# A vision tower's head: sliced first loads that TensorE follows, and the class query on another PSUM bank

## What was changed

SyncE first issues, for each of the 4 blocks of 128 inputs, the slice of the convolution weights and the slice of patch group 0, with a semaphore for each pair; then the two rests, patch group 1, and only then the vectors and the other weights. TensorE computes groups 0 and 1 together (`conv_first`), block by block, in banks 0 and 1. The weight means and bias rows follow groups 2 to 4 in place of 0 to 2. The statistics and the query of the class token use bank 7 in place of 2 and 3; the query is multiplied inside `window_kv` and `window_kv` no longer waits for `gq_used`. ScalarE no longer waits for `w_first_in` before its first eviction, and does the class token's rstd after the second eviction of `window_kv`.

```diff
@@ -316,14 +316,17 @@
                 load(x_main[g % XRING], a["x_main"][g], f"x_in{g % XRING}")
                 load(x_rest[g % XRING][0:K_REST, :], a["x_rest"][g], f"x_in{g % XRING}")
 
-            load(w_conv, a["w_conv"], "w_conv_in")
-            load(w_convr[0:K_REST, :], a["w_convr"], "w_conv_in")
-            load_x(0)
+            for k in range(4):
+                load(w_conv[:, k, :], a["w_conv"][:, k, :], f"first_in{k}")
+                load(x_main[0][:, k, :], a["x_main"][0][:, k, :], f"first_in{k}")
+            load(w_convr[0:K_REST, :], a["w_convr"], "x_in0")
+            load(x_rest[0][0:K_REST, :], a["x_rest"][0], "x_in0")
+            load_x(1)
             load(vec[:, :], a["vec"], "w_first_in")
             load(ident[:, :], a["ident"], "w_first_in")
             load(w_kv, a["la_wkv"], "w_first_in")
             load(w_lq, a["la_wq"], "w_first_in")
-            for g in range(1, XRING):
+            for g in range(2, XRING):
                 load_x(g)
             load(wtok[:, 0:512], a["la_proj_w"], "w_tok_in")
             load(wtok[:, 512:1024], a["mod_w"], "w_tok_in")
@@ -409,10 +412,22 @@
                 last.then_inc(sem("q_brow"), 1)
 
 
-            def conv(i, beside=None):
-
-
-                for g in range(2 * NCG):
+            def conv_first():
+
+                for kk in range(4):
+                    pe.wait_ge(sem(f"first_in{kk}"), 32)
+                    for m in range(2):
+                        mm(ps[:, m, 0:CONV_N], w_conv[:, kk, m * P:(m + 1) * P], x_main[0][:, kk, :],
+                           start=(kk == 0), stop=False)
+                pe.wait_ge(sem("x_in0"), 32)
+                for m in range(2):
+                    mm(ps[:, m, 0:CONV_N], w_convr[0:K_REST, m * P:(m + 1) * P], x_rest[0][0:K_REST, :],
+                       start=False, stop=True).then_inc(sem("conv_ready"), 1)
+
+            def conv(i, beside=None, first=0):
+
+
+                for g in range(first, 2 * NCG):
                     c, m = g // 2, g % 2
                     r = (NCG * i + c) % XRING
                     if m == 0:
@@ -552,7 +567,7 @@
             def class_stats():
                 pe.wait_ge(sem("cls_cols"), 1)
                 for k in range(2):
-                    last = mm(ps[:, 2, 0:2], avg[:, :], small[:, 2 * k:2 * k + 2], start=(k == 0), stop=(k == 1))
+                    last = mm(ps[:, 7, 0:2], avg[:, :], small[:, 2 * k:2 * k + 2], start=(k == 0), stop=(k == 1))
                 last.then_inc(sem("cls_stat"), 1)
 
             def class_query():
@@ -560,7 +575,7 @@
                 pe.wait_ge(sem("w_tok_in"), 80)
                 for q in range(4):
                     for k in range(2):
-                        last = mm(ps[32 * q:32 * q + 32, 3, 0:QC], small[:, 16 + 64 * k:16 + 64 * k + 32],
+                        last = mm(ps[32 * q:32 * q + 32, 7, 0:QC], small[:, 16 + 64 * k:16 + 64 * k + 32],
                                   w_gq[:, k, q, :], start=(k == 0), stop=(k == 1))
                 last.then_inc(sem("gq_ready"), 1)
 
@@ -858,11 +873,10 @@
                     last.then_inc(sem("fc2_ready"), 1)
 
 
-            pe.wait_ge(sem("w_conv_in"), 32)
-
             pe.wait_ge(sem("bank_filled"), 1)
-            conv(0, {0: weight_means, 1: kv_bias, 2: q_bias, 3: class_stats, 5: class_query})
-            window_kv(0, [("w_kv_ready", 1), ("gq_used", 1)])
+            conv_first()
+            conv(0, {2: weight_means, 3: kv_bias, 4: q_bias, 5: class_stats}, first=2)
+            window_kv(0, [("w_kv_ready", 1)], {6: class_query})
             for i in range(1, 4):
                 conv(i)
                 window_kv(i)
@@ -1257,9 +1271,8 @@
 
 
             ln_exp_table()
-            act.wait_ge(sem("w_first_in"), 64)
-            conv_evac(0, {4: class_norm})
-            kv_evac(0)
+            conv_evac(0)
+            kv_evac(0, {1: class_norm})
             for i in range(1, 4):
                 conv_evac(i)
                 kv_evac(i)
@@ -1569,7 +1582,7 @@
                                            ALU.mult)
                 last.then_inc(sem("cls_cols"), 1)
                 dve.wait_ge(sem("cls_stat"), 1)
-                link(V.tensor_copy(small[:, 6:8], ps[:, 2, 0:2]))
+                link(V.tensor_copy(small[:, 6:8], ps[:, 7, 0:2]))
                 link(V.tensor_tensor(small[:, 5:6], small[:, 6:7], small[:, 6:7], ALU.mult))
                 link(V.tensor_tensor(small[:, 8:9], small[:, 7:8], small[:, 5:6], ALU.subtract))
                 V.tensor_scalar(small[:, 8:9], small[:, 8:9], 0.0, EPS_LN, ALU.max, ALU.add).then_inc(sem("cls_var"), 1)
@@ -1585,7 +1598,7 @@
                                            float(C), ALU.mult, ALU.mult)
                 last.then_inc(sem("cls_bcast"), 1)
                 dve.wait_ge(sem("gq_ready"), 1)
-                V.tensor_copy(gq, ps[:, 3, 0:QC]).then_inc(sem("gq_used"), 1)
+                V.tensor_copy(gq, ps[:, 7, 0:QC]).then_inc(sem("gq_used"), 1)
                 dve.wait_ge(sem("gq_used"), 1)
                 link(V.tensor_tensor(small[:, 4:6], vec[:, VCOL["class_emb"]:VCOL["class_emb"] + 2],
                                      vec[:, VCOL["ga_proj_b"]:VCOL["ga_proj_b"] + 2], ALU.add))
```

## What the kernel has to compute

```python
# x: (64, 3, 168, 168) f32; conv_w: (256, 3, 14, 14), stride 14
pe = jax.lax.conv_general_dilated(pixel_values, conv_w, (14, 14), 'VALID', ...)   # 12 x 12 patches, 588 -> 256
red = grid.mean(axis=(3, 5)) ...                # mean of each 3 x 3 window, 16 windows an image
win = grid.transpose(...).reshape(b, 16, 9, 256)
q  = _ln(red, la_ln_q_g, la_ln_q_b) @ la_wq
kv = _ln(win, la_ln_kv_g, la_ln_kv_b) @ la_wkv
# softmax attention of each window's query over its 9 patches, projection: local_out
gq = (_ln(class_emb, ga_ln_q_g, ga_ln_q_b) @ ga_wq)   # the class query, the same for all images
# class attention over the 16 windows, mod_w, then on 17 tokens an image:
h = tok(x)
h = h + attn0(_layernorm(h))
h = h + moe(_layernorm(h))        # shared-key attention and 8 experts, top 2
h = h + retention(_layernorm(h))
h = h + ternary_mlp(_layernorm(h))
```

## Baseline

| | before |
|---|---|
| median of 3 runs | 914.62 us (912.88 to 920.13) |
| the profiled execution | 922.75 us, span 920.9 us |
| mean granted TensorE clock in it | 0.954 |
| busy: TensorE / VectorE / ScalarE / GpSimd | 838.5 / 484.4 / 268.1 / 152.6 us |
| share of the span | 91% / 53% / 29% / 17% |

### Its profile

The page is one execution under the profiler, slowest core; times in us unless marked ns, Lnnn a source line. Parts: engine busy times, 40 slices in busy tenths (PEclk is TensorE's granted clock), DMA queues, the critical chain, the costliest instruction groups (busy, mean ns, idle before and its releaser), DMA issues. The chain is left out here.

```text
span 920.9 us, 13337 instructions
## 1 busy us (share of the span) xinstructions
PE 838.5 (91%) x5580; PEld 631.2 (69%) x5580; DVE 484.4 (53%) x795; ACT 268.1 (29%) x580; POOL 152.6 (17%) x164
## 2 busy tenths in 40 slices
PE   6999999989999899687889989896868999999988
PEld 3677677678566567576657868765656888767766
DVE  2242633633899989856607987773262111565220
ACT  1233233243433233244341121222422111313331
POOL 0315044040024406000002322100000222100000
PEclk9999999999999999798898999898779999999999
DMA  9512213210121100090102000000002002000000
GB/s 311 178 41 79 89 32 117 74 45 2 41 79 35 44 1 0 1 354 20 58 29 94 0 1 1 1 0 2 1 1 98 1 1 92 0 1 1 13 13 25
DMA packets 13237, 45.52 MB, mean 49 GB/s; under 512 B 2617, under 2 KB 5669, under 8 KB 12281
## 3 DMA queue, kind: packets, MB, share of 16 engines
q1 hardware_dynamic: 12408, 44.63, 13.5%
q0 software_dynamic: 768, 0.04, 0.4%
HBM read 43.48 MB, written 1.15 MB: 48 GB/s over the span
## 5 line engine op out<-in xcount | busy, mean ns | idle before, releaser
L699 PE MATMUL ps<-yT,arena 128*128 128x272 f32 x576 | 146.9, 399 | 11.2 <-DVE arena L1949 9.1
L423 PE MATMUL ps<-arena 128*128 128x384 f32 x384 | 134.5, 493 | 9.1 <-DMA arena<-x_rest_dram 9.1
L699 PEld LDWEIGHTS ps<-yT,arena 128*128 128x128 f32 x576 | 110.6, 193 | 36.4 <-issue 9.1
L450 PE MATMUL ps<-arena 128*128 128x257 f32 x576 | 130.9, 385 | 4.4 <-ACT arena L1001 3.4
L450 PEld LDWEIGHTS ps<-arena 128*128 128x128 f32 x576 | 109.1, 191 | 27.4 <-ACT arena L1001 8.8
L423 PEld LDWEIGHTS ps<-arena 128*128 128x128 f32 x384 | 73.6, 192 | 58.9 <-issue 11.3
L1391 POOL TENSOR_TENSOR arena<-arena 128x272 f32<-128x272 f32 x64 | 51.3, 803 | 376.7 <-ACT arena L1197 366.5
L1949 DVE TENSOR_TENSOR arena<-arena,ps 128x272 f32<-128x272 f32 x72 | 31.3, 436 | 125.0 <-POOL arena L1391 76.4
L725 PE MATMUL ps<-arena 128*128 128x272 f32 x288 | 79.5, 401 | 1.6 <-DVE arena L1949 1.5
L1197 ACT ACTIVATE arena<-ps 128x272 f32<-128x272 f32 x72 | 28.3, 397 | 163.9 <-PE ps L699 163.9
L1001 ACT ACTIVATE arena<-ps 128x514 f32<-128x514 f32 x72 | 43.1, 600 | 89.4 <-PE ps L450 84.0
(11 more groups left out here) (284 smaller groups left out, 1195.1 us busy)
## 6 DMA issues: line engine op xcount, KB each, us to landing
arena<-x_main_dram SPq DMA_DIRECT2D x24, 768.0 KB
arena<-experts_dram SPq DMA_DIRECT2D x9, 768.0 KB, 11.9
arena<-weights_scratch SPq DMA_DIRECT2D x4, 1088.0 KB, 7.6
arena<-x_rest_dram SPq DMA_DIRECT2D x24, 114.0 KB
arena<-w_dram SPq DMA_DIRECT2D x2, 1024.0 KB, 6.5
out_dram<-hT SPq DMA_DIRECT2D x4, 272.0 KB, 2.8
wattn<-attn_qkvg_dram SPq DMA_DIRECT2D x1, 1024.0 KB, 9.8
wtok<-l_qkv_dram SPq DMA_DIRECT2D x1, 768.0 KB
```

The lines of the kernel that those rows point to most:

```text
L423: mm(ps[:, g % 2, 0:CONV_N], w_conv[:, kk, m * P:(m + 1) * P], x_main[r][:, kk, :], start=(kk == 0), stop=False)
L450: last = mm(ps[:, b + s, 0:KVN], patch_emb[:, kk, j * P:(j + 1) * P], w_kvc[:, kk, s, 0:KVN], start=(kk == 0), stop=(kk == 1))
L699: last = mm(ps[:, 2 + 2 * (n % 2) + w, 0:CH], w_exp[:, e, w, k, h * P:(h + 1) * P], yT[:, k, cols(s, c)], start=(k == 0), stop=(k == 1))
```

## A guess before measuring

TensorE was taken as the limit of the first 38 us. From 914.6 us, 3.1 for the earlier start and 0.4 for the class query were subtracted, giving 911.1 us, range 907.5 to 915.0.

## On the chip

New time over old: 0.995, so faster.

The changed kernel takes 913.68 us (median of 20 runs, 909.1 to 917.64), the kernel before 917.72 us (20 runs, 912.78 to 922.54): ratio 0.995, 95% interval 0.993 to 0.997. The gain is about 4 us. One of the later executions of the kernel before, beside the experiments, took 1,460.37 us at a granted clock of 0.556; the ratios leave it out. The profiled execution of the changed kernel has a span of 907.8 us at a mean granted clock of 0.962, that of before 920.9 us at 0.954.

What follows compares the result with a forecast made beforehand.

Steps and rivals of the forecast that it cites:

- The cause: Start of the kernel: slices let TensorE begin when the first 320 KB pair lands, near 5.0 us instead of 9.08.
- The step that failed: First loads: the old start needs 1,470 KB, 1.5 MB are moved by about 7 us, landing trails by about 2 us.
- The slow spell: TensorE's first 5.3 us of work run at half speed, again after the early start, ending at 10.3 us.
- The new wait ahead of group 2: Group 2 reuses bank 0 with nothing filling the gap; two evictions of 0.49 us put its start at 15.1 us.
- The other weights: They land some 2.3 us later, scaled by about 15.5, still ahead of the means behind group 2 at 18.5.
- That the slices do not starve TensorE: First groups: slices come every 1.2 us and each takes TensorE 2.6 us, so it does not run short.
- The class query: Ahead of the window products, the wait for VectorE's copy of it, 0.4 us between 37.3 and 37.73, goes.
- Rigid shift: Everything behind the first 38 us should move earlier unchanged, as no stage waits on a fixed time.
- The clock: Granted clock, 0.90 in 300 to 400 us: another such 100 us stretch would cost some 8 us, about 919 us.

## Afterwards

### Why the prediction was right, and where it was not

The prediction, 911.1 us from 914.6, a gain of 3.5 us within 907.5 to 915.0, held in size: 913.68 from 917.72, a gain of 4.0 us. The main cause is that TensorE starts earlier (3.90 instead of 9.08 us) on a part of the kernel where it is the limit, and that what is left of this behind the first products, 4.3 us, is kept to the end. The part of the change that brings it is mostly another than was forecast: TensorE no longer waits for the two small loads of the last 76 inputs.

That the sum came so near is in part luck. The first two groups were through 1.7 us earlier than forecast (12.57 instead of 14.3), and two waits that were not in the sum, for the patches of the next group and for the scaled weights, took 1.1 and 0.3 us back; and the 914.6 us from which it was counted was the median of three runs, where twenty gave 917.72.

- **The cause.** It was argued that the slices bring TensorE's start forward, from 9.08 to about 5.0 us. In the changed kernel two waits are gone at once: the one for whole loads, and the one for the two small loads of the last 76 of the 588 inputs, which now are waited for only ahead of their own matmul. The second carries the gain. With whole loads and no wait for the small ones TensorE starts at 6.17 us, and VectorE's first instruction on the window products comes at 51.93 us, against 51.43 in the changed kernel and 55.72 before. With that one wait put back TensorE starts at 8.88 and the instruction comes at 55.06. So the wait for the small loads is worth 3.1 us and the slices 0.5 us; with the slow spell at the start taken as equally long in all three, 2.7 and 0.9 us (an estimate). In the kernel before, putting the small loads behind the two main ones and waiting for them only ahead of their own matmul brought the instruction from 55.72 to 53.69, and the time down by 2.1 us at equal clock (about 1.1 to either side). The new order of the loads is a condition: where the weights' small load stood ahead of the patches' main load, the last packet of the latter ended at 8.42 us, and at 5.78 in the new order.
- **The step that failed** is the reading of 9.08 us as the time for 1,470 KB to land, with 2 us of lag behind the bytes. Placed ahead of the small loads, 1,280 KB in two whole loads land at 6.17 us; only the patches' small load takes until about 9. Nor do the bytes come in the order of the queue: of the 1.5 MB moved by 7 us some belonged to the next loads (the first packet of the key and value weights starts at 6.00), while 16 of the 128 packets of the patches' main load were still to end. From a load's last packet to the trace's last report of its landing it was 0.95 us for the patches' small load, and 0.4 us for the main one with the small loads behind it, not 2. The first pair of slices, put at 5.0, landed at 3.90.
- **The slow spell** was expected to last 5.3 us again. The first 16 records took 7.21 us, with the slow ones up to 7.88 us, 4.0 us from the start. No run shows what sets it: it was 3.1 to 5.9 us in the eight profiled kernels.
- **The new wait ahead of group 2** was put on ScalarE's evictions, with a start at 15.1 us. It is there, but the bank was free at 12.82, 0.25 us behind the last matmul of both groups, and the patches of the next column group held TensorE until 13.90. The start came 1.2 us earlier than forecast, and the release from elsewhere. Here too the small load of 76 rows was last (13.86), with the main one in by 12.13; to wait for it only ahead of its own matmul would let this group start at 12.82 (an estimate; no run shows it).
- **The other weights** were to land 2.3 us later; they landed 4.8 us later (16.04 instead of 11.25). 1.1 us of that is due to the slices: with whole loads in the same order they are in at 14.97. The other 3.7 us came with the second patch group put ahead of them. VectorE had them scaled at 17.48, and the means, forecast to start at 18.5 with 3 us in hand, started at 17.53 with none.
- **That the slices do not starve TensorE** held: 16 records took 7.21 us with slices and 6.80 to 7.22 without. But of the 2.27 us by which the slices bring the start forward, 0.4 went in a longer slow spell, 0.9 in the wait for the next column group and 0.4 in that for the weights.
- **ScalarE's first eviction** was not priced. It is a condition of the whole gain: with its wait for the weights put back TensorE idled for 5.2 us, came back at a granted clock of 0.50 (1.2 GHz), and VectorE's first instruction on the window products came at 56.20, 0.5 us later than before the change (918.06 us).
- **The class query** at 0.4 us: 0.46 in a run with it alone.
- **Rigid shift.** The 4.3 us of the head are still 4.3 at the first reduction of the class attention (213.5 us before, 209.2 after), and the last 128.20 us are as long in both. The 1.7 and 7.1 us between, by which the two traces differ further, are the same TensorE records in less time, and not the change: the granted clock stood at 0.50 for 3.4 and 13.6 us less, which at half speed is 1.7 and 6.8 us, and 20 runs each put the difference at 4.0.
- **The clock** as the strongest way to end slower was a fair size, 8 us, but it moves both kernels from run to run, by more than the change gains: in the two traces TensorE's clock stood at 0.50 for 86.0 us in all before the change and for 69.2 us after.

### What to carry to other kernels

Before cutting the first loads into slices, ask which of them lands last and whether the first instructions need it: loads put behind the ones needed first, and their wait moved to where the data is read, cost no further transfer and were worth three to six times the slices. Price an earlier start against everything that then comes too late, the eviction that frees the bank, the next block of data, the weights behind it in the queue; each of these took back part of 5.2 us. And where run-to-run spread is twice the effect, compare traces at the same instruction near the change, not whole spans, take off what the slow spell at the start differs by, and compare whole times at equal granted clock.

### What was not expected of the hardware

- The slow spell at the start has no fixed length. The first 8 records of the same group took 5.25, 5.28, 4.33 and 4.17 us in four executions that start at 9.08, 6.24, 8.97 and 8.73 us, where 8 later records take 2.74: about 1 us that the code does not decide, as far as these runs show. The Trainium skill, "TensorE: Matmul & The Clock Gate", Part 1, says that the number of slow matmuls at the start varies from run to run; these traces, of kernels with the same first matmuls, agree. The windows print a granted clock of 1.00 over the spell, but the trace's record of the clock begins only where the slow records end: at 14.39, 12.16, 12.35 and 11.79 us in these four. So a printed 1.00 at the start of a span says nothing of the clock, and the spell is read from the durations.
- The trace reports when parts of a load have landed: a load of 76 rows has 4 such reports, one of 128 or 64 rows with 16, one of 12 rows with 12. The 114 KB load of 76 rows took 1.8 us from its first packet to its last with fewer than 4 packets at a time on average, behind 4.2 us of waiting from its issue.
- Cutting 1,280 KB of first loads into eight pieces of 128 and 192 KB took the first 10 us from 283 to 208 GB/s, the six further issues included.
- The time follows the granted clock closely: over 20 runs of the changed kernel at 0.953 to 0.962 a line falls by 8.3 us for each 0.01. What sets it from run to run was not looked into.
